# A state-space layer and expert block on eight cores: decayed C to GpSimd, last x and two roots to ScalarE, a shared step ahead of the last carried state

## The chip, the cores and the metric

One Trainium2 chip, all 8 cores. Each core takes one sequence of 512 tokens of 256 features, with the same weights. The time is the device time of the slowest core, in microseconds; an execution's own time is told beside the span, which runs from the first instruction to the last.

## The reference

For each sequence `x` (512 x 256, float32):

```python
y = layernorm(x) @ W_in                       # z | x, B, C | dt
x_, B, C = silu(causal_dwconv(xBC, 4 taps))
dt = softplus(dt + dt_bias)                   # 4 heads
# state-space scan of 4 heads of 128, state 64:
#   S_t = exp(-exp(A_log) dt_t) S_(t-1) + B_t (dt_t x_t)^T ;  y_t = C_t S_t + D x_t
yg = y * silu(z)
v = (yg * rsqrt(mean(yg*yg) + 1e-5) * norm_w) @ W_out
x = x + layernorm(v)
h = layernorm(x)
shared = (silu(h @ sh_gate) * (h @ sh_up)) @ sh_down      # 704 wide
routed = sum over 16 experts of comb[e] * ((silu(h @ g_e) * (h @ u_e)) @ d_e)   # 176 wide, 4 chosen
x = x + layernorm(routed + sigmoid(h @ sh_gate_w) * shared)
```

## The kernel before

Tokens lie in four quarters of 128 (`q`, QS = 4), two halves of two quarters (`i`, PAIR = 2). Each engine has its program written out by hand, and semaphores alone order them: an instruction that waits holds up all that stands behind it in its engine's queue. Engines are called by name in the text and PE (TensorE), DVE (VectorE), ACT (ScalarE), POOL (GpSimd) and SP (SyncE) in the rows.

*Ahead of the scan (0 to 27 us).* x is normalised and turned; W_in is loaded and split in a high and a low part (ScalarE the high, `high_win` L484, GpSimd the low, L384; VectorE the high part of z's columns, L721); TensorE makes z, x, B, C and dt in products of three matmuls (`three`, L1105). VectorE does the older taps of the convolution and the softplus of dt (L750 to L767) between them, ScalarE the exponential and logarithm in it (L516, L518). GpSimd waits for `a_lo` and then builds the masks of the decay (`masks`, L406), two of 512 columns a quarter.

*The scan.* For each quarter `q`: TensorE makes the log decays (`log_decay`, and `log_decay_from_start` for q from 1), ScalarE their exponentials (L525, L529), VectorE `xs` = x dt (`scale_x`, L781), `mix` (`decay_scores`, L790), `bw` = decayed B (`decay_b`, L798), `ce` = decayed C with `carry`, the decay over the quarter (`decay_c`, L809 and L810), and the state (`carry_on`, L821). TensorE turns x (`turn_x`), makes the part inside the quarter (`scan_inside`, L1263), the carried part (`scan_carried`, L1248) and the next state (`next_state`, L1286). VectorE adds D x (`skip_path`, L827; the product itself is GpSimd's `skip`, L412) and gates (`gate`, L836, makes `yg`). ScalarE squares `yg`, GpSimd adds the squares (L423, L428).

*Between the layers.* For each half `i`: `project_out` (L1303) for its two quarters and `sum_squares` (L1309) on TensorE; `out_stats` on VectorE ends in `ve1` (L859, L855); GpSimd takes the root by `pow` (`power_1`, L432); `residual` (L865) makes `x1`; `residual_stats` and `norm_stats` end in `ve2`; GpSimd takes the second root (`power_2`, L438) and then waits for `xn2_even_done`; `normalise` makes the even quarter on VectorE (L893) and the odd one on ScalarE (L587); `turn_x2` (L1320), `high_x2` (ScalarE, L591) and `low_x2` (VectorE, L897) turn and split it. Half 0 is done ahead of the last quarter's scan, half 1 amid the shared steps.

*The experts.* `STEPS` lists 6 chunks of the shared expert for the first token half, the same for the second, then the 22 routed chunks. A step `s` is `up` (gate and up products, six matmuls each, L1107 to L1109 or L1362), ScalarE's `silu_gate`, VectorE's `hidden` (L1013), ScalarE's `hidden_high` (L634), VectorE's `hidden_low` (L1026), and `down` (L1414 to L1416) two steps later. `after_up` and `amid_up` put other work behind a step or between its gate and up products. Weights come by SP's queue into three raw buffers (`load_raw`, which waits for `w_lo_done`), ScalarE makes their high part (`high_weights`, L573) and GpSimd the low one (`low_weights`, L416). EARLY is 6: the step at which the second half begins, with `route(1)` and the logits of the router (`turn_logits`, L1429) about it.

Of the kernel before, what the change touches and what calls it, by code (L numbers as in the profile page):

```python
# [117 lines left out]
def sandwich_kernel(nc, x, w_in, w_out, small_d, gates_w, moe_w, ident_d, causal_d, later_d, index_d, out):  # L118
# [44 lines left out]
    with whole:  # L163
# [40 lines left out]
        dt_y, dt_neg, dt_nabs, dt_e, dt_l, dt, a_dt = (  # L204
            alloc(n, [P, QS * HEADS]) for n in ("dt_y", "dt_neg", "dt_nabs", "dt_e", "dt_l", "dt", "a_dt"))
# [103 lines left out]
        with nc.Block() as block:  # L309
# [162 lines left out]
            def _(act):  # L472
# [109 lines left out]
                def normalise(i):  # L582

                    act.wait_ge(sem("shift2_done"), i + 1)
                    if i:
                        act.wait_ge(sem("t2_filled"), i)
                    nc.scalar.activation(xn2[:, 1, :], x1[:, i * PAIR + 1, :], ACT.Identity, bias=shift2[:], scale=rs2[:, 1:2]).then_inc(sem("xn2_odd_done"), 1)  # L587
# [100 lines left out]
            def _(dve):  # L688
# [111 lines left out]
                def decay_c(q):  # L800

                    dve.wait_ge(sem("cum_done"), q)
                    if q == 1:
                        dve.wait_ge(sem("silu_c_done"), 2)
                    if q >= 3:
                        dve.wait_ge(sem("y_filled"), q - 1)
                        dve.wait_ge(sem("state_done"), q - 1)
                    started = p_cum[:, 0:2 * P].rearrange("p (g l) -> p g l", g=2)
                    nc.vector.tensor_tensor(ce[q % 2][:], started.unsqueeze(2).to_broadcast([P, 2, 2, P]), c_act[:, :, tokens(q)].unsqueeze(1).to_broadcast([P, 2, 2, P]), ALU.mult).then_inc(sem("ce_done"), 1)  # L809
                    nc.vector.tensor_copy(carry[q % 2][:].unsqueeze(2), started[:, :, P - 1:P]).then_inc(sem("carry_done"), 1)  # L810

# [730 lines left out]
```

## Time and profile before

| what | us |
|---|---|
| median of 3 runs (lowest, highest) | 179.77 (179.76, 179.83) |
| the profiled execution's own time | 180.6 |
| span of its slowest core (4) | 178.8 |
| spans of the others | 176.7 to 178.7 |
| busy: TensorE, VectorE, ScalarE, GpSimd | 166.6, 110.4, 91.3, 85.9 |

The profile is of core 4 unless it says otherwise. A row of the timeline gives start and duration in us, engine, line, operation, the tiles written and read, shapes and count, and in brackets how long the engine had been idle and what ended it. Tiles go by their names in the program; all banks of PSUM are called `bank`.

### The profile page before, as it was taken

How to read it: one execution, taken by the hardware profiler on the slowest of the kernel's cores; microseconds unless marked ns; L12 is line 12 of the kernel's file. 1: busy time of each engine (PE TensorE's matmuls, PEld its weight loads, DVE VectorE, ACT ScalarE, POOL GpSimd, SP SyncE). 2: the span in 40 equal slices, each digit the busy share in tenths (PEclk: the TensorE clock that was granted, in tenths of full speed). 3: DMA queues.
4: the chain of work that ended last, by engine and by line, in shares of the span. 5: the costliest groups of instructions: out<-in, count | busy, mean ns of one | idle time of the engine just before them, and what ended most of it. 6: DMA issues, size and time to landing. Idle time of an engine off the chain costs nothing.

```text
span 178.8 us, 2929 instructions; the slowest of 8 cores (176.7 to 178.8 us)
## 1 busy us (share of the span) xinstructions
PE 166.6 (93%) x1033; PEld 145.6 (81%) x1033; DVE 110.4 (62%) x252; ACT 91.3 (51%) x165; POOL 85.9 (48%) x81
## 2 busy tenths in 40 slices
PE   5799999996889999999999999999999999999980
PEld 4477867995769989978878888888888888889980
DVE  0569997978748469746367765554444445545583
ACT  3375999843733543483246454444444444443331
POOL 7295599856559400074254654444444444440031
PEclk9999999999999999999999999999999999999996
DMA  5881700003323420024947799866666899530003
GB/s 118 185 248 15 252 4 0 2 0 88 105 49 88 99 80 0 2 58 70 309 127 187 197 181 134 192 199 214 165 154 148 125 167 90 153 62 4 0 0 117
DMA packets 11215, 19.61 MB, mean 110 GB/s; under 512 B 1840, under 2 KB 4784, under 8 KB 11200
## 3 DMA queue, kind: packets, MB, share of 16 engines
q1 hardware_dynamic: 10768, 19.27, 45.1%
q10 hardware_dynamic: 432, 0.15, 0.5%
q8 instruction: 8, 0.13, 0.3%
q14 instruction: 7, 0.06, 0.2%
HBM read 18.86 MB, written 0.56 MB: 109 GB/s over the span
## 4 chain that ended last, share of the span: by engine, by line
PE 59%; DVE 12%; DMA 9%; ACT 7%; issue 6%; SPq 3%; POOL 2%; POOLq 0%; DVEq 0%; ACTq 0%
PE bank L1107 12%; PE bank L1109 12%; PE bank L1108 11%; PE bank L1414 5%; PE bank L1415 5%; PE bank L1416 5%; DMA win_raw<-in_W_in 5%; DMA win_raw<-in_moe 3%; PE bank L1303 3%; SPq L347 2%; DVE bank L1013 2%; DVE conv L741 1%; ACT conv L507 1%; PE bank L1263 1%; POOL w_lo L416 1%
## 5 line engine op out<-in xcount | busy, mean ns | idle before, releaser
L416 POOL TENSOR_TENSOR w_lo<-win_raw,w_hi 128x768 fp32r<-128x768 f32 x15 | 27.7, 1847 | 35.3 <-ACT w_hi L573 34.7
L634 ACT ACTIVATE seg_hi<-bank 128x512 fp32r<-128x512 f32 (+2 forms) x36 | 18.1, 502 | 44.3 <-DVE bank L1013 44.2
L416 POOL TENSOR_TENSOR win_lo<-win_raw,win_hi 128x768 fp32r<-128x768 f32 (+1 forms) x13 | 23.4, 1804 | 24.7 <-ACT win_hi L573 24.1
L1026 DVE TENSOR_TENSOR seg_lo<-bank,seg_hi 128x512 fp32r<-128x512 f32 (+1 forms) x34 | 19.7, 581 | 16.9 <-ACT seg_hi L634 16.5
L1010 DVE TENSOR_TENSOR weighted<-bank,spread 128x512 f32<-128x512 f32 (+1 forms) x24 | 15.5, 647 | 22.4 <-ACT bank L624 22.2
L1107 PE MATMUL bank<-xt_hi,win_hi 128*128 128x512 f32 (+1 forms) x80 | 28.9, 361 | 0.4 <-DVE bank L1013 0.3
L1109 PE MATMUL bank<-xt_hi,win_lo 128*128 128x512 f32 (+1 forms) x80 | 28.4, 355 | 0.0
L1108 PE MATMUL bank<-xt_lo,win_hi 128*128 128x512 f32 (+1 forms) x80 | 28.3, 354 | 0.0
L1107 PE MATMUL bank<-xt_hi,w_hi 128*128 128x512 f32 (+1 forms) x74 | 26.0, 352 | 0.0
L1109 PE MATMUL bank<-xt_hi,w_lo 128*128 128x512 f32 (+1 forms) x74 | 25.8, 349 | 0.0
L1108 PE MATMUL bank<-xt_lo,w_hi 128*128 128x512 f32 (+1 forms) x74 | 25.8, 349 | 0.0
L1013 DVE TENSOR_TENSOR bank<-weighted,bank 128x512 f32<-128x512 f32 (+2 forms) x36 | 20.8, 577 | 5.7 <-ACT weighted L622 2.8
L624 ACT ACTIVATE bank<-bank 128x512 f32<-128x512 f32 (+1 forms) x24 | 13.2, 548 | 11.0 <-PE bank L1109 11.0
L1107 PEld LDWEIGHTS bank<-xt_hi,win_hi 128*128 128x128 f32 x80 | 15.0, 188 | 3.3 <-ACT b_tok L558 0.5
L1414 PE MATMUL bank<-w_hi,seg_hi 128*128 128x256 f32 x60 | 17.0, 283 | 0.0
L1109 PEld LDWEIGHTS bank<-xt_hi,win_lo 128*128 128x128 f32 x80 | 15.0, 188 | 2.3
L1416 PE MATMUL bank<-w_hi,seg_lo 128*128 128x256 f32 x60 | 16.9, 281 | 0.0
L1415 PE MATMUL bank<-w_lo,seg_hi 128*128 128x256 f32 x60 | 16.9, 281 | 0.0
L1108 PEld LDWEIGHTS bank<-xt_lo,win_hi 128*128 128x128 f32 x80 | 15.1, 188 | 1.7
L1109 PEld LDWEIGHTS bank<-xt_hi,w_lo 128*128 128x128 f32 x74 | 13.9, 188 | 1.9
L1107 PEld LDWEIGHTS bank<-xt_hi,w_hi 128*128 128x128 f32 x74 | 13.9, 188 | 1.6
L1108 PEld LDWEIGHTS bank<-xt_lo,w_hi 128*128 128x128 f32 x74 | 13.9, 188 | 1.5
(206 smaller groups left out, 348.8 us busy)
## 6 DMA issues: line engine op xcount, KB each, us to landing
win_raw<-in_moe SPq DMA_DIRECT2D x27, 384.0 KB, 4.1
spread<-comb_scratch SPq DMA_DIRECT2D x7, 256.0 KB, 6.8
spread<-comb_scratch SPq DMA_DIRECT2D x4, 224.0 KB, 4.9
spread<-comb_scratch SPq DMA_DIRECT2D x4, 192.0 KB, 6.4
spread<-comb_scratch SPq DMA_DIRECT2D x4, 160.0 KB, 4.2
x_in<-in_x SPq DMA_DIRECT2D x2, 256.0 KB, 4.9
win_raw<-in_W_in SPq DMA_DIRECT2D x2, 256.0 KB, 7.2
win_raw<-in_W_in SPq DMA_DIRECT2D x1, 512.0 KB, 9.2
```

The source lines that it names most:

```text
L416: nc.gpsimd.tensor_tensor(w_lo[slot_of(c)][:, w_cols(c)], raw[c % RAW_SLOTS][:, w_cols(c)], f32(w_hi[slot_of(c)][:, w_cols(c)]), ALU.subtr ...
L624: nc.scalar.activation(p_g[b][:, cols], p_g[b][:, cols], ACT.Silu).then_inc(sem("silu_g_done"), 1)
L634: nc.scalar.activation(h_hi[h_slot(s)][rows, cols], hidden_bank(s)[rows, cols], ACT.Copy).then_inc(sem("h_hi_done"), 1)
L1010: nc.vector.tensor_tensor(weighted[b][:, cols], p_g[b][:, cols], spread[r % SPREAD_SLOTS][:, cols], ALU.mult).then_inc(sem("weighted_done" ...
L1013: nc.vector.tensor_tensor(hidden_bank(s)[rows, cols], weighted[b][rows, cols], hidden_bank(s)[rows, cols], ALU.mult).then_inc(sem("hidden_ ...
L1026: nc.vector.tensor_tensor(dst, hidden_bank(s)[rows, cols], f32(h_hi[h_slot(s)][rows, cols]), ALU.subtract).then_inc(sem("h_lo_done"), 1)
L1107: nc.tensor.matmul(dst, lh, rh, start=start, stop=False)
L1108: nc.tensor.matmul(dst, lh, rl, start=False, stop=False)
L1109: return nc.tensor.matmul(dst, ll, rh, start=False, stop=stop)
L1414: nc.tensor.matmul(dst, hh[:, tokens(q)], hi, start=(s == (0, EARLY)[q // PAIR] and q % PAIR == 0), stop=False, skip_group_check=True)
L1415: nc.tensor.matmul(dst, hh[:, tokens(q)], lo, start=False, stop=False, skip_group_check=True)
L1416: last = nc.tensor.matmul(dst, hl[:, tokens(q)], hi, start=False, stop=(s in (EARLY - 1, FIRST_ROUTED - 1, LAST_HALVES[q // PAIR][1])), sk ...
```

## The change

`decay_c` goes from VectorE to GpSimd; ScalarE's exponential is now written to SBUF (`started`), from which the state takes its factor, so that the `carry` copies go. The scaling of the last quarter's x goes to ScalarE, in four instructions. For half 0 the two roots are taken on ScalarE as exp(-0.5 ln(v)), with two small constants, and both quarters are normalised on VectorE; half 1 keeps `pow` and ScalarE's odd quarter. Several of VectorE's operations take other forms. `w_o` is scaled at the head of GpSimd's queue, `skip(3)` stands between the first two `low_weights`, and GpSimd no longer waits while half 0 is normalised. On TensorE shared step 1 goes ahead of the output projections of quarters 2 and 3, with the last carried state between its gate and up products; `down_all(EARLY - 2)` goes from ahead of step EARLY to between its products, ahead of the logits. `hidden_low(1)` goes ahead of `residual(1)`.

```diff
 # GpSimd
+nc.gpsimd.memset(eps[:], LN_EPS)
+nc.gpsimd.memset(eps_sq[:], LN_EPS * LN_EPS)
...
+def scale_w_o():
+    pool.wait_ge(sem("dt_nabs_done"), 1)
+    pool.wait_ge(sem("wo_loaded"), 16)
+    pool.wait_ge(sem("small_loaded"), 16)
+    nc.gpsimd.tensor_tensor(w_o[:], w_o[:], over(norm_col, D_MODEL), ALU.mult).then_inc(sem("w_o_done"), 1)
...
+def decay_c(q):
+    pool.wait_ge(sem("cum_done"), q)
+    if q == 1:
+        pool.wait_ge(sem("silu_c_done"), 2)
+    if q >= 3:
+        pool.wait_ge(sem("y_filled"), q - 1)
+    nc.gpsimd.tensor_tensor(ce[q % 2][:], started[q % 2][:].unsqueeze(2).to_broadcast([P, 2, 2, P]), c_act[:, :, tokens(q)].unsqueeze(1).to_broadcast([P, 2, 2, P]), ALU.mult).then_inc(sem("ce_done"), 1)
...
+def power_2():
+    pool.wait_ge(sem("ve2_done"), 1)
     nc.gpsimd.tensor_tensor(rs2[:], ve2[:], power[:, 0:PAIR], ALU.pow).then_inc(sem("rs2_done"), 1)
+    pool.wait_ge(sem("xn2_even_done"), 2)
...
+scale_w_o()
 for q in range(QS):
     masks(q)
...
 skip(0)
+decay_c(1)
 skip(1)
-pool.wait_ge(sem("wo_loaded"), 16)
-nc.gpsimd.tensor_tensor(w_o[:], w_o[:], over(norm_col, D_MODEL), ALU.mult).then_inc(sem("w_o_done"), 1)
 skip(2)
-skip(3)
 squares(0)
 squares(1)
-power_1(0)
+decay_c(2)
 low_weights(0)
-power_2(0)
+skip(3)
 low_weights(1)
+decay_c(3)
 low_weights(2)
 squares(2)
 squares(3)
 low_weights(3)
-power_1(1)
+power_1()
 low_weights(4)
-power_2(1)
+power_2()
 low_weights(5)
 # ScalarE
 def decay_from_start(q):
     act.wait_ge(sem("cum_filled"), q)
-    nc.scalar.activation(p_cum[:, 0:2 * P], p_cum[:, 0:2 * P], ACT.Exp).then_inc(sem("cum_done"), 1)
+    if q >= 3:
+        act.wait_ge(sem("ce_done"), q - 2)
+        act.wait_ge(sem("state_done"), q - 1)
+    nc.scalar.activation(started[q % 2][:], p_cum[:, 0:2 * P].rearrange("p (g l) -> p g l", g=2), ACT.Exp).then_inc(sem("cum_done"), 1)
...
+def out_scale():
+    act.wait_ge(sem("ve1_done"), 1)
+    nc.scalar.activation(log_v1[:], ve1[:], ACT.Ln, bias=eps_sq[:]).then_inc(sem("log_v1_done"), 1)
+    act.wait_ge(sem("log_v1_done"), 1)
+    nc.scalar.activation(rs1[:], log_v1[:], ACT.Exp, scale=-0.5).then_inc(sem("rs1_done"), 1)
+
+def norm_scale():
+    act.wait_ge(sem("mv2_done"), 1)
+    nc.scalar.activation(log_v2[:].unsqueeze(2), mv2[:, :, 1:2], ACT.Ln, bias=eps[:]).then_inc(sem("log_v2_done"), 1)
+    act.wait_ge(sem("log_v2_done"), 1)
+    nc.scalar.activation(rs2[:], log_v2[:], ACT.Exp, scale=-0.5).then_inc(sem("rs2_done"), 1)
...
+def scale_last_x():
+    q = QS - 1
+    act.wait_ge(sem("tok_filled"), QS)
+    act.wait_ge(sem("y_filled"), q - 1)
+    act.wait_ge(sem("state_filled"), q - 1)
+    for h in range(HEADS):
+        last = nc.scalar.activation(xs[q % 2][:, h, :], p_tok[:, h * P:(h + 1) * P], ACT.Copy, scale=dt[:, q * HEADS + h:q * HEADS + h + 1])
+    last.then_inc(sem("xs_done"), 1)
...
 decay_from_start(2)
+out_scale()
+scale_last_x()
+norm_scale()
 decay(3)
-normalise(0)
 decay_from_start(3)
 high_x2(0)
 # VectorE
-nc.vector.tensor_scalar(dt_neg[:], dt_y[:], -1.0, None, ALU.mult).then_inc(sem("dt_step"), 1)
-dve.wait_ge(sem("dt_step"), 3)
-nc.vector.tensor_tensor(dt_nabs[:], dt_y[:], dt_neg[:], ALU.min).then_inc(sem("dt_nabs_done"), 1)
+nc.vector.scalar_tensor_tensor(dt_nabs[:], dt_y[:], -1.0, dt_y[:], ALU.mult, ALU.min).then_inc(sem("dt_nabs_done"), 1)
...
     last.then_inc(sem("mv1_done"), 1)
-    square_mean(i)
     dve.wait_ge(sem("mv1_done"), i + 1)
-    dve.wait_ge(sem("sse_done"), i + 1)
-    nc.vector.scalar_tensor_tensor(ve1[:].unsqueeze(2), sse[:].unsqueeze(2), LN_EPS, mv1[:, :, 1:2], ALU.mult, ALU.add).then_inc(sem("ve1_done"), 1)
...
     dve.wait_ge(sem("sq_filled"), (i + 1) * PAIR)
+    if i == 0:
+        nc.vector.scalar_tensor_tensor(ve1[:].unsqueeze(2), p_sq[i].unsqueeze(2), LN_EPS / D_INNER, mv1[:, :, 1:2], ALU.mult, ALU.add).then_inc(sem("ve1_done"), 1)
+        return
+    nc.vector.tensor_scalar(p_sq[i], p_sq[i], 1.0 / D_INNER, LN_EPS, ALU.mult, ALU.add).then_inc(sem("sse_done"), 1)
+    dve.wait_ge(sem("sse_done"), 1)
+    nc.vector.scalar_tensor_tensor(ve1[:].unsqueeze(2), p_sq[i].unsqueeze(2), LN_EPS, mv1[:, :, 1:2], ALU.mult, ALU.add).then_inc(sem("ve1_done"), 1)
...
 def normalise(i):
+    dve.wait_ge(sem("mv2_done"), i + 1)
     dve.wait_ge(sem("rs2_done"), i + 1)
-    nc.vector.scalar_tensor_tensor(shift2[:], mv2[:, 1, 0:1], -1.0, rs2[:, 1:2], ALU.mult, ALU.mult).then_inc(sem("shift2_done"), 1)
     if i:
+        nc.vector.scalar_tensor_tensor(shift2[:], mv2[:, 1, 0:1], -1.0, rs2[:, 1:2], ALU.mult, ALU.mult).then_inc(sem("shift2_done"), 1)
         dve.wait_ge(sem("t2_filled"), i)
-    nc.vector.tensor_scalar(xn2[:, 0, :], x1[:, i * PAIR, :], mv2[:, 0, 0:1], rs2[:, 0:1], ALU.subtract, ALU.mult).then_inc(sem("xn2_even_done"), 1)
+    norm_quarter(i, 0).then_inc(sem("xn2_even_done"), 1)
+    if i == 0:
+        norm_quarter(i, 1).then_inc(sem("xn2_odd_done"), 1)
+
+def norm_quarter(i, j):
+    return nc.vector.scalar_tensor_tensor(xn2[:, j, :], x1[:, i * PAIR + j, :], mv2[:, j, 0:1], rs2[:, j:j + 1].to_broadcast([P, D_MODEL]), ALU.subtract, ALU.mult)
...
 decay_scores(1)
-decay_c(1)
...
 carry_on(1)
-decay_c(2)
 residual(0)
...
 normalise(0)
-scale_x(3)
 decay_scores(3)
 low_x2(0)
 skip_path(2)
 carry_on(2)
-decay_c(3)
 gate(2)
...
 hidden(1)
+hidden_low(1)
 residual(1)
-hidden_low(1)
 # TensorE
 def rest_of_scan():
-    scan_carried(QS - 1)
     for q in range(PAIR, QS):
         project_out(q)
...
-after_up = {0: rest_of_scan, EARLY + 2: lambda: mark(0), EARLY + 5: spread_first, FIRST_ROUTED: lambda: mark(1)}
-amid_up = {EARLY: turn_logits, EARLY + 4: turn_comb}
+after_up = {1: rest_of_scan, EARLY + 2: lambda: mark(0), EARLY + 5: spread_first, FIRST_ROUTED: lambda: mark(1)}
+def end_first_half():
+    down_all(EARLY - 2)
+    turn_logits()
+
+amid_up = {1: lambda: scan_carried(QS - 1), EARLY: end_first_half, EARLY + 4: turn_comb}

 for s in range(LAST_WHOLE + 1):
     if s == EARLY:
         route(1)
-        down_all(s - 2)
     up(s, amid_up.get(s))
```

## Rows read from the trace of the kernel before

**Rows 1.** The page: its head, and the chain that ended last by engine (section 4).
```profile
span 178.8 us, 2929 instructions; the slowest of 8 cores (176.7 to 178.8 us)
...
PE 59%; DVE 12%; DMA 9%; ACT 7%; issue 6%; SPq 3%; POOL 2%; POOLq 0%; DVEq 0%; ACTq 0%
```

**Rows 2.** Busy time by stage, core 4; the first line names the columns.
```profile
core 4: us, PE busy (x) PEld busy (x) DVE busy (x) ACT busy (x) POOL busy (x), PEclk, DMA share, GB/s
...
27.00:41.00 14.00, 13.56 (x97) 11.91 (x95) 11.71 (x28) 10.35 (x15) 11.61 (x13) 1.00 0.00 1
41.00:54.00 13.00, 10.53 (x67) 8.70 (x65) 9.11 (x24) 6.71 (x11) 7.55 (x9) 1.00 0.33 83
...
100.00:165.00 65.00, 65.00 (x381) 57.18 (x380) 33.62 (x52) 29.89 (x48) 27.80 (x16) 1.00 0.69 144
```

**Rows 3.** Timeline of TensorE, 42 to 67 us: start, duration, in brackets the idle before.
```profile
42.70 0.67 PE L1286 MATMUL bank<-xs,bw 128*64 128x128 f32 x8 [0.44 <-DVE bw L798]
...
44.26 0.66 PE L1320 MATMUL bank<-ident,xn 128*128 128x128 f32 x4 [0.90 <-DVE xs L781]
...
48.04 1.13 PE L1248 MATMUL bank<-ce,state 128*128 128x256 f32 x4 [0.50 <-DVE ce L809]
...
51.52 1.97 PE L1303 MATMUL bank<-w_o,yg 128*128 128x256 f32 x8 [0.62 <-DVE yg L836]
...
61.32 0.60 PE L1320 MATMUL bank<-ident,xn 128*128 128x128 f32 x4
...
66.22 0.43 PE L1429 MATMUL bank<-ident,logit_rows 36*128 36x36 f32 x4
```

**Rows 4.** Timeline of VectorE, softplus of dt.
```profile
16.50 0.17 DVE L754 TENSOR_SCALAR dt_neg<-dt_y 128x16 f32<-128x16 f32 x1
```

**Rows 5.** Timeline of ScalarE, 16 to 44 us.
```profile
16.92 0.22 ACT L516 ACTIVATE dt_e<-dt_nabs 128x16 f32<-128x16 f32 x1 [1.79 <-DVE dt_nabs L756]
...
37.92 0.37 ACT L529 ACTIVATE bank<-bank 128x256 f32<-128x256 f32 x1 [0.32 <-PE bank L1201]
...
43.31 0.60 ACT L587 ACTIVATE xn<-x,shift,rs 128x256 f32<-128x256 f32 x1 [0.91 <-DVE shift L890]
```

**Rows 6.** Timeline of VectorE, 38 to 44 us.
```profile
38.53 0.16 DVE L855 SCALAR_TENSOR_TENSOR ve<-sse,mv 128x2 f32<-128x2 f32 x1
38.88 0.61 DVE L821 SCALAR_TENSOR_TENSOR state<-state,carry,bank 128x128 f32<-128x128 f32 x2 [0.18 <-PE bank L1286]
...
40.06 0.87 DVE L865 SCALAR_TENSOR_TENSOR x<-bank,rs,x_in 128x256 f32<-128x256 f32 x2
...
43.12 0.16 DVE L890 SCALAR_TENSOR_TENSOR shift<-mv,rs 128x1 f32<-128x1 f32 x1 [0.48 <-POOL rs L438]
43.20 0.41 DVE L893 TENSOR_SCALAR xn<-x,mv,rs 128x256 f32<-128x256 f32 x1
```

**Rows 7.** Timeline of GpSimd, 19 to 42 us.
```profile
19.90 1.04 POOL L406 TENSOR_TENSOR seg_hi<-causal,a_hi 128x512 fp32r<-128x512 f32 x1 [3.48 <-DVE a_lo L767]
...
30.11 1.90 POOL L448 TENSOR_TENSOR w_o<-w_o,small 128x1024 f32<-128x1024 f32 x1
...
38.77 0.70 POOL L432 TENSOR_TENSOR rs<-ve,power 128x2 f32<-128x2 f32 x1 [1.58 <-DVE ve L855]
39.44 1.82 POOL L416 TENSOR_TENSOR w_lo<-win_raw,w_hi 128x768 fp32r<-128x768 f32 x1
```

**Rows 8.** Timeline of VectorE, 54 to 63 us.
```profile
54.50 0.68 DVE L855 SCALAR_TENSOR_TENSOR ve<-sse,mv 128x2 f32<-128x2 f32 x1
...
62.59 0.69 DVE L897 TENSOR_TENSOR xt_lo<-bank,xt_hi 128x512 fp32r<-128x512 f32 x1 [0.84 <-ACT xt_hi L591]
```

**Rows 9.** Timeline of GpSimd, 53 to 56 us.
```profile
53.34 1.83 POOL L416 TENSOR_TENSOR win_lo<-win_raw,win_hi 128x768 fp32r<-128x768 f32 x1
```

**Rows 10.** Timeline of VectorE, core 0, about 12 us.
```profile
12.02 0.71 DVE L721 CAST win_hi<-win_raw 128x1024 fp32r<-128x1024 f32 x1
```

**Rows 11.** GpSimd's groups, core 0, below 11.9 us and 12.6 to 13.4 us.
```profile
L384 POOL TENSOR_TENSOR win_lo<-win_raw,win_hi 128x512 fp32r<-128x512 f32 x1 | 1.3, 1298 | 0.0
...
L384 POOL TENSOR_TENSOR win_lo<-win_raw,win_hi 128x512 fp32r<-128x512 f32 x1 | 1.7, 1737 | 0.0
```

More of the change, by code:

```diff
@@ L203, in sandwich_kernel @@
         dt_rows = alloc("dt_rows", [2 * HEADS, SEQ])
-        dt_y, dt_neg, dt_nabs, dt_e, dt_l, dt, a_dt = (
-            alloc(n, [P, QS * HEADS]) for n in ("dt_y", "dt_neg", "dt_nabs", "dt_e", "dt_l", "dt", "a_dt"))
+        dt_y, dt_nabs, dt_e, dt_l, dt, a_dt = (
+            alloc(n, [P, QS * HEADS]) for n in ("dt_y", "dt_nabs", "dt_e", "dt_l", "dt", "a_dt"))
         a_hi = alloc("a_hi", [P, QS * HEADS], F32R)
@@ L215, in sandwich_kernel @@
         ce = [alloc(f"ce{i}", [P, 2, 2, P]) for i in range(2)]
-        carry = [alloc(f"carry{i}", [P, 2]) for i in range(2)]
+        started = [alloc(f"started{i}", [P, 2, P]) for i in range(2)]
         state = alloc("state", [P, 2, P])
@@ L222, in sandwich_kernel @@
         sq_sum = [alloc(f"sq_sum{i}", [P, P]) for i in range(2)]
-        st1 = alloc("st1", [P, PAIR, 6]); mv1 = alloc("mv1", [P, PAIR, 2]); sse = alloc("sse", [P, PAIR])
-        ve1 = alloc("ve1", [P, PAIR]); rs1 = alloc("rs1", [P, PAIR])
+        st1 = alloc("st1", [P, PAIR, 6]); mv1 = alloc("mv1", [P, PAIR, 2])
+        ve1 = alloc("ve1", [P, PAIR]); rs1 = alloc("rs1", [P, PAIR]); log_v1 = alloc("log_v1", [P, PAIR])
         offset = alloc("offset", [P, QS])
@@ L227, in sandwich_kernel @@
         st2 = alloc("st2", [P, PAIR, 6]); mv2 = alloc("mv2", [P, PAIR, 2])
-        ve2 = alloc("ve2", [P, PAIR]); rs2 = alloc("rs2", [P, PAIR]); shift2 = alloc("shift2", [P, 1])
+        log_v2 = alloc("log_v2", [P, PAIR]); ve2 = alloc("ve2", [P, PAIR]); rs2 = alloc("rs2", [P, PAIR]); shift2 = alloc("shift2", [P, 1])
         xn2 = alloc("xn2", [P, PAIR, D_MODEL])
@@ L580, in squares, with normalise @@
                     nc.scalar.activation(ysq[q % 2][:], yg[q % 2][:], ACT.Square).then_inc(sem("ysq_done"), 1)
[L582 to L587, printed above, removed]
+                def out_scale():
[16 more added lines that the diff above has]
+                    last.then_inc(sem("xs_done"), 1)
+                def normalise():
+                    act.wait_ge(sem("shift2_done"), 1)
+                    act.wait_ge(sem("t2_filled"), 1)
+                    nc.scalar.activation(xn2[:, 1, :], x1[:, PAIR + 1, :], ACT.Identity, bias=shift2[:], scale=rs2[:, 1:2]).then_inc(sem("xn2_odd_done"), 1)
                 def high_x2(i):
@@ L667, in _ @@
                     if s == EARLY - 4:
-                        normalise(1)
+                        normalise()
                     if s == EARLY - 3:
@@ L798, in decay_b @@
                     nc.vector.tensor_tensor(bw[q % 2][:], by_head(p_seg[q % 2][:])[:, :, P - 1:P].to_broadcast([P, HEADS, STATE]), b_tok[:, q, :].unsqueeze(1).to_broadcast([P, HEADS, STATE]), ALU.mult).then_inc(sem("bw_done"), 1)
[L800 to L810, printed above, removed]
                 def carry_on(q):
@@ L818, in carry_on @@
                     dve.wait_ge(sem("y_filled"), q + 1)
-                    dve.wait_ge(sem("carry_done"), q)
+                    dve.wait_ge(sem("cum_done"), q)
                     for g in range(2):
-                        last = nc.vector.scalar_tensor_tensor(state[:, g, :], state[:, g, :], carry[q % 2][:, g:g + 1], p_state[:, g * P:(g + 1) * P], ALU.mult, ALU.add)
+                        last = nc.vector.scalar_tensor_tensor(state[:, g, :], state[:, g, :], started[q % 2][:, g, P - 1:P], p_state[:, g * P:(g + 1) * P], ALU.mult, ALU.add)
                     last.then_inc(sem("state_done"), 1)
@@ L883, in norm_stats, with normalise @@
                     last.then_inc(sem("mv2_done"), 1)
+                    if i:
+                        dve.wait_ge(sem("mv2_done"), i + 1)
+                        nc.vector.tensor_scalar(ve2[:].unsqueeze(2), mv2[:, :, 1:2], LN_EPS, None, ALU.add).then_inc(sem("ve2_done"), 1)
+                def normalise(i):
                     dve.wait_ge(sem("mv2_done"), i + 1)
-                    nc.vector.tensor_scalar(ve2[:].unsqueeze(2), mv2[:, :, 1:2], LN_EPS, None, ALU.add).then_inc(sem("ve2_done"), 1)
-                def normalise(i):
                     dve.wait_ge(sem("rs2_done"), i + 1)
-                    nc.vector.scalar_tensor_tensor(shift2[:], mv2[:, 1, 0:1], -1.0, rs2[:, 1:2], ALU.mult, ALU.mult).then_inc(sem("shift2_done"), 1)
                     if i:
+                        nc.vector.scalar_tensor_tensor(shift2[:], mv2[:, 1, 0:1], -1.0, rs2[:, 1:2], ALU.mult, ALU.mult).then_inc(sem("shift2_done"), 1)
                         dve.wait_ge(sem("t2_filled"), i)
-                    nc.vector.tensor_scalar(xn2[:, 0, :], x1[:, i * PAIR, :], mv2[:, 0, 0:1], rs2[:, 0:1], ALU.subtract, ALU.mult).then_inc(sem("xn2_even_done"), 1)
+                    norm_quarter(i, 0).then_inc(sem("xn2_even_done"), 1)
[3 more added lines that the diff above has]
+                    return nc.vector.scalar_tensor_tensor(xn2[:, j, :], x1[:, i * PAIR + j, :], mv2[:, j, 0:1], rs2[:, j:j + 1].to_broadcast([P, D_MODEL]), ALU.subtract, ALU.mult)
                 def low_x2(i):
@@ L1196, in log_decay_from_start @@
                     else:
-                        pe.wait_ge(sem("carry_done"), q - 1)
+                        pe.wait_ge(sem("cum_done"), q - 1)
                     for g in range(2):
@@ L1394, in up @@
                     else:
-                        pe.wait_ge(sem("carry_done"), QS - 1)
+                        pe.wait_ge(sem("cum_done"), QS - 1)
                     gate_or_up(p_u[b], U_OFF).then_inc(sem("u_filled"), 1)
```

20 lines of the change are left out of this document (6 added, 14 removed).

## The prediction

> **What bounds the kernel now.** The page first: the slowest core spans 178.8 us and the chain that ended last lies 59% on TensorE and 12% on VectorE [rows 1]. Then the table of stages: from 100 to 165 us TensorE is busy all of the time, and from 27 to 41 us 13.56 of 14, but from 41 to 54 us only 10.53 of 13 [rows 2]. So 2.5 us can be had where the scan of the last two token quarters hands over to the experts' first steps. TensorE's timeline says what it waits for there [rows 3]: 0.44 us for `bw` (L798), 0.90 for the last `xs` (L781), 0.50 for `ce` (L809), 0.62 for `yg` (L836). All four are VectorE's work; VectorE has one queue, and the first token half's normalisation stands in it ahead of them. What the page calls TensorE-bound behind 54 us keeps its length, so a microsecond saved before it is saved at the end, unless a later wait takes it.
>
> **The change, part by part.** I use the clock of the trace before; what all engines have gained by then is added at the end.
>
> *Softplus.* `dt_neg` (L754, starts 16.50) and L756 (0.21 later) become one instruction [rows 4]. ScalarE had sat idle 1.79 us for that result [rows 5], and the chain that ended last runs through its next instructions. Gain 0.20 us, carried by every engine. Between nothing (another wait stands beside it) and 0.21 I take 0.20, since ScalarE waits for nothing else there.
>
> *w_o scaled at the head of GpSimd's queue.* 1.90 us [rows 7] goes into the 3.48 us that GpSimd idles before the first mask [rows 7]. It is hidden if W_out has landed by 16.7; if not, the masks come up to 1 us late, which the hole that its removal leaves behind `skip` takes up. Two more memsets are hidden at the start. Cost 0; bounds 0 and +0.3.
>
> *Decayed C on GpSimd.* A mask of the same size and kind takes 1.04 us [rows 7], so I price each `decay_c` at 1.04 (VectorE's took 0.68, at 0.60 a turn). q=1 is ready about 30.4, TensorE wants it at 32.5. q=2: ScalarE ends `cum` at 37.92 + 0.37 = 38.29 [rows 5], GpSimd runs 38.36 to 39.40, TensorE wants it at 40.14. Both hidden. The `carry` copies (0.06 a turn) vanish. If 4-D operands made it 2 us, q=2 would be 0.3 late.
>
> *First two roots by logarithm on ScalarE.* `ve1` is ready at 38.69 now (0.16 from 38.53) and `pow` takes 0.70 [rows 6, 7]. Now one VectorE instruction fewer stands ahead: ready 38.50. Ln and Exp at 0.22 each [rows 5] with a hand-over of about 0.03 give `rs1` at 38.98. `residual(0)` then starts behind the state at 39.40 (38.88, two turns of 0.26, without `ce` and `carry`) instead of 40.06 [rows 6]: 0.66 earlier. The residual takes 0.87 and its statistics as long as now, so `mv2` is ready at 41.45; Ln and Exp give `rs2` at 41.96 in place of about 43.08. `bw` (2), which TensorE waits for at 42.70 [rows 3], comes at 41.84: TensorE does it at 42.1, gap gone.
>
> *Last x on ScalarE.* Four instructions of 128 columns. With two operands by pointer 256 columns take 0.60 us, without 0.37 [rows 5]; so each is between 0.27 and 0.5, the four 1.1 to 2.0. From 39.45 (turned x) they end by 40.6 to 41.45, ahead of `mv2`. The `xs` that TensorE waited for until 44.26 [rows 3] is then three microseconds early. I take 1.5 us, at no cost.
>
> *The recast normalisation.* Here is the price that matters. Before, GpSimd was held still (it waited for `xn2`) while VectorE normalised: L893 in 0.41 us [rows 6]. Now it runs on: `decay_c(2)` to 39.40, `low_weights(0)` 1.82 [rows 7] to 41.2, `skip(3)` to 42.17, `low_weights(1)` right behind. VectorE wants two `scalar_tensor_tensor` of 256 with both inputs in SBUF at 41.98. What that does is in the trace: at 54.50 the L855 of two elements, inputs in SBUF, took 0.68 us in place of 0.16 and ended at 55.18 [rows 6, 8], just as GpSimd's subtraction (53.34 + 1.83 = 55.17) ended [rows 9]. On core 0 the cast of L721, from 12.02 in 0.71 us [rows 10], got in between two GpSimd subtractions and the second took 1737 ns, not 1298 [rows 11]. So the one that waits gets in when the other's instruction ends, and the other then waits in its turn. I take it so: the even quarter goes at 42.17 to 42.5, `low_weights(1)` next, until 44.31, and the odd quarter ends at 44.58.
> The Trainium skill, SBUF — State Buffer, section "Who interferes with whom", says that a VectorE instruction with two SBUF inputs contends with a GpSimd instruction that reads SBUF, and that the loser blocks for the whole instruction. By that rule the recast doesn't free the two engines of one another, and the sum is the one below; were it not so, the sum would be that of the first rival. On core 4, rows 8 and 9 agree.
>
> *From there to the projections.* Odd quarter 44.58; TensorE turns it to 44.95, ScalarE and VectorE split it (0.60, 0.69), meanwhile `mix` 45.2, scan inside 45.25 to 46.1, first shared step 46.1 to 47.9 (before, scan inside and this step filled the 2.62 us from 44.92 to 47.54, where the wait for `ce` began [rows 3]: 0.9 and 1.7). Now the second step's gate half (six matmuls, 0.7) stands ahead of the carried state, its other half behind: 1.4 us of work in place of the 0.50 and 0.62 us of waiting. Carried state 48.6 to 49.5, second half of the step to 50.1, two projections of 1.8 each: the fourth ends at 53.7, with the 0.20 of softplus 53.5. Before it ended at 51.52 + 1.97 = 53.49 [rows 3]. So even, but with 1.4 us of the experts' work already done.
>
> *The second token half.* Does that 1.4 us survive? Its normalisation starts from the fourth projection. The collision of [rows 8] goes (`ve1` now reads PSUM, 0.52 us), but `residual(1)` stands behind `hidden_low(1)`, and I find it at +2.43 us behind the projection against +2.51; `rs2` about 0.3 earlier. TensorE wants the turned half at +6.45 where it wanted it at 61.32, +7.83 [rows 3], so its slack is used up: `low_x2(1)`, at 62.59 before [rows 8], ends at +9.0 in place of +9.8. With the down-projection put behind the gate half and the logits turned sooner (66.22 before [rows 3]) the step behind it starts about 1.05 us sooner relative to the projection, of the 1.4 plus 0.3 that would be had without that chain. Bounds 0.6 and 1.7; I take 1.05.
>
> Sum: 0.0 - 1.05, so about 1.0 us faster. Span 178.8 to 177.8. The profiled execution stands at 180.6 us (1.8 around its span) and the median of the runs shown at 179.77; I take the difference from the median: **178.75 us**.
>
> **The rivals.**
> *Both quarters pass at once* (0.27). VectorE's two instructions are back to back, and it may not let go between them; no row shows two such instructions against a waiting GpSimd. Then the odd quarter ends at 42.85, 1.73 us sooner, and TensorE runs from 42 to 54 without a gap: 1.05 + 1.75 = 2.8 faster, 177.0.
> *VectorE comes a little late* (0.16). It beats `low_weights(1)` by about 0.2 to 0.3 us. If the four scalings of x or Ln and Exp take 0.3 us longer, the even quarter waits for `low_weights(1)` (to 44.0) and the odd one for `decay_c(3)`: the odd ends at 45.4, 0.8 behind my forecast: 179.5. Against it: the ends of ScalarE's work above.
> *Slower: GpSimd keeps VectorE out until its own queue runs dry* (0.16). `skip(3)`, `low_weights(1)`, `decay_c(3)` and `low_weights(2)` are ready one behind another to about 46.8; held so long, the odd quarter ends at 47.4, 2.8 late: 1.75 us slower, 181.5. It turns slower than before once the odd quarter ends behind about 45.6. For it: nothing stops GpSimd any more. Against it: rows 10 and 11, where it let VectorE in.
> That a part does nothing it says (Ln and Exp fetching a function table, say) I take into the last two: both functions already stand under one table at 17 us.
>
> **How the numbers follow.** My case has 0.41. Its time alone is 178.2 to 179.3. The range reaches from the first rival to beyond the second, leaving out the slower one: 176.7 to 180.1. This kernel's measurement can tell about 0.2%, 0.36 us. Faster: nearly all of my case (0.39), 0.27, and 0.06 of the late case, 0.72. Same: 0.02 and 0.07, 0.09. Slower: 0.16 and 0.03, 0.19.
>
> **What would show it.** In the trace after: `dt_nabs` 0.2 us sooner; L809's work under GpSimd at about 1.04 us, with TensorE no longer waiting for it; `residual(0)` near 39.2; the two normalising instructions on VectorE, the first about 0.5 us long and the second about 2 us, ending with GpSimd's `w_lo`; TensorE idle near 43 to 45 for `xn2` and nowhere else before 54; the collision at 54.5 gone. If both quarters take under 0.6 us, the first rival is right; if the first takes 2 us, the second. I would be wrong altogether if TensorE waits anew for `ce`, or if its wait for the second half's `xt_lo` grows past a microsecond.

## The result, and the profile after

The changed kernel takes 179.44 us in the median against 179.81 for the one before on the same chip. The ratio is 0.997, with a 95% interval of 0.996 to 0.9981: 0.5 us faster, where the prediction had said 1.0. One of the 20 executions, at 196.56 us, was in a slower state of the chip that any kernel can meet, and the ratio compares the means of the others, which is why it gives 0.5 us where the medians lie 0.37 apart. The profiled execution took 179.05 us.

First the page: its head, the granted clock in 40 slices (one slice is 4.4 us), and the chain that ended last.

```profile
span 177.3 us, 2930 instructions; the slowest of 8 cores (175.1 to 177.3 us)
...
PEclk9999999999699999999999999999999999999999
...
PE 70%; DVE 10%; issue 6%; DMA 4%; ACT 3%; POOL 3%; SPq 2%; POOLq 0%; DVEq 0%; ACTq 0%
```

Against [rows 1] the chain is now TensorE's to 70%. One slice, about 44 to 49 us, has a 6 in the clock; before, none had. Span and mean granted clock of each core say how many cores this is true of:

```profile
core 0: 175.1 us, clock 0.993
core 1: 177.0 us, clock 0.990
core 2: 177.3 us, clock 0.990
core 3: 177.1 us, clock 0.983
core 4: 175.6 us, clock 0.992
core 5: 175.5 us, clock 0.993
core 6: 175.4 us, clock 1.000
core 7: 176.7 us, clock 0.985
```

The whole-span clock tells the groups apart by a few thousandths only (0.992 and more, 0.990 and less); the spans do it by more than 1 us (175.1 to 175.6 and 176.7 to 177.3), and so does the stage from 41 to 54 us, where cores 1, 2, 3 and 7 were granted 0.87 and the others 1.00. I read both groups: core 4, the core of the rows before, which kept its clock, and core 2, which didn't. TensorE of core 4:

```profile
41.92 0.41 PE L1349 MATMUL bank<-ident,xn 128*128 128x128 f32 x2 [0.17 <-DVE xn L926]
43.77 0.44 PE L1349 MATMUL bank<-ident,xn 128*128 128x128 f32 x2 [1.44 <-DVE xn L926]
44.42 1.13 PE L1292 MATMUL bank<-mix,xs 128*128 128x128 f32 x8 [0.21 <-issue]
...
47.52 1.02 PE L1277 MATMUL bank<-ce,state 128*128 128x256 f32 x4
...
49.09 3.61 PE L1332 MATMUL bank<-w_o,yg 128*128 128x256 f32 x16
...
64.35 0.44 PE L1458 MATMUL bank<-ident,logit_rows 36*128 36x36 f32 x4 [0.31 <-ACT logit_rows L680]
```

The four waits of [rows 3] are gone; one of 1.44 us for `xn` has come, between the turning of the even and of the odd quarter, and 0.31 for the logits. All four projections now run in one piece. VectorE of core 4, with the first half's residual, the two normalising instructions as one group of 2.55 us, and the second half's residual and low part:

```profile
38.45 0.87 DVE L890 SCALAR_TENSOR_TENSOR x<-bank,rs,x_in 128x256 f32<-128x256 f32 x2
...
41.17 2.55 DVE L926 SCALAR_TENSOR_TENSOR xn<-x,mv,rs 128x256 f32<-128x256 f32 x2 [0.36 <-ACT rs L610]
...
55.10 0.87 DVE L890 SCALAR_TENSOR_TENSOR x<-bank,rs,x_in 128x256 f32<-128x256 f32 x2
...
61.04 0.69 DVE L930 TENSOR_TENSOR xt_lo<-bank,xt_hi 128x512 fp32r<-128x512 f32 x1 [0.32 <-ACT xt_hi L629]
```

GpSimd beside it (`ce` is decayed C):

```profile
37.43 1.27 POOL L423 TENSOR_TENSOR ce<-started,c_act 128x512 f32<-128x512 f32 x1 [1.18 <-ACT started L547]
...
40.44 1.05 POOL L414 TENSOR_TENSOR xd<-conv,small 128x512 f32<-128x512 f32 x1
41.44 1.99 POOL L433 TENSOR_TENSOR w_lo<-win_raw,w_hi 128x768 fp32r<-128x768 f32 x1
43.39 1.45 POOL L423 TENSOR_TENSOR ce<-started,c_act 128x512 f32<-128x512 f32 x1
```

Read the two together: VectorE's pair starts at 41.17 and is held by `skip(3)` to 41.49. `low_weights(1)` then takes 1.99 us, not the 1.83 of its neighbours (held by the even quarter); the odd quarter waits for its end at 43.43; and `decay_c(3)`, 1.27 us unhindered, takes 1.45. Each passes when the other's instruction ends.

ScalarE of core 4, first root and last x:

```profile
37.58 0.29 ACT L602 ACTIVATE log_v<-ve,eps_sq 128x2 f32<-128x2 f32 x1 [0.23 <-DVE ve L880]
37.91 0.20 ACT L604 ACTIVATE rs<-log_v 128x2 f32<-128x2 f32 x1
38.49 1.14 ACT L618 ACTIVATE xs<-bank,dt 128x128 f32<-128x128 f32 x4 [0.38 <-PE bank L1270]
```

Now core 2, the slowest. The same lines of TensorE:

```profile
43.84 0.47 PE L1349 MATMUL bank<-ident,xn 128*128 128x128 f32 x2 [1.45 <-DVE xn L926]
44.48 2.04 PE L1292 MATMUL bank<-mix,xs 128*128 128x128 f32 x8 [0.18 <-issue]
...
49.00 1.03 PE L1277 MATMUL bank<-ce,state 128*128 128x256 f32 x4
```

and its stretches of 1 us (busy, granted clock):

```profile
core 2: us, PE busy (x), PEclk, DMA share, GB/s
...
42.00:43.00 1.00, 0.39 (x2) 1.00 0.79 240
43.00:44.00 1.00, 0.17 (x1) 1.00 0.43 157
44.00:45.00 1.00, 0.82 (x4) 0.56 0.13 15
45.00:46.00 1.00, 1.00 (x7) 0.50 0.90 292
46.00:47.00 1.00, 1.00 (x7) 0.50 0.22 86
47.00:48.00 1.00, 1.00 (x8) 0.74 0.00 0
48.00:49.00 1.00, 1.00 (x11) 1.00 0.48 99
```

Behind the wait the granted clock stood at half (1.2 GHz, not 2.4) until about 47.5: eight matmuls of L1292 took 2.04 us, not 1.13, and the carried state starts 4.52 us behind their start where core 4 needs 3.10. 1.4 us were lost, after the same wait (1.45 and 1.44 us).

### The profile page after: what moved, and what is told of

It is laid out like the page before. It is cut to its first block, busy times and chain, and to the rows that moved or that the text cites. A ratio compares the mean times of both kernels' runs of the same rounds, so it can differ in the third digit from the quotient of the medians.

```text
span 177.3 us, 2930 instructions; the slowest of 8 cores (175.1 to 177.3 us)
## 1 busy us (share of the span) xinstructions
PE 167.4 (94%) x1033; PEld 147.1 (83%) x1033; DVE 109.4 (62%) x242; ACT 92.4 (52%) x172; POOL 88.8 (50%) x84
## 4 chain that ended last, share of the span: by engine, by line
PE 70%; DVE 10%; issue 6%; DMA 4%; ACT 3%; POOL 3%; SPq 2%; POOLq 0%; DVEq 0%; ACTq 0%
PE bank L1136 13%; PE bank L1138 12%; PE bank L1137 12%; PE bank L1445 5%; PE bank L1444 5%; PE bank L1443 5%; PE bank L1332 4%; PE bank L1150 4%; DMA win_raw<-in_moe 3%; PE bank L1292 2%; DVE bank L1042 2%; SPq L347 2%; DVE xn L926 1%; POOL win_lo L433 1%; PE bank L1178 1%
```

## The experiments

Three questions: is it the alternation of VectorE and GpSimd that makes the wait; is it the wait that lowers the clock, and what does each cost; what do the order of TensorE and the other parts bring. The first four runs shared a chip on which the kernel before took 181.03 us, the next four one with 179.81, the last four one with 179.93; every kernel is compared with those.

**Hold GpSimd** between `skip(3)` and `low_weights(1)`:

```diff
 skip(3)
+pool.wait_ge(sem("xn2_odd_done"), 1)
 low_weights(1)
```

> The kernel after, with GpSimd held still ahead of low_weights(1) until VectorE has normalised the odd quarter. Theory (the odd quarter waits 1.4 us for the port that low_weights(1) holds, and TensorE's clock falls behind that wait on some cores): the two normalising instructions take 0.9 us together in place of 2.54, TensorE waits under 0.3 us for xn2, the granted clock is 1.00 from 41 to 54 us on every core, and the spans are about 173.5 to 174.5 us (the undisturbed cores of the kernel after have 175.4, less 1.4): 3 to 4 us faster than before. Rival (TensorE's 1.4 us are spent waiting anyway, for mix or the carried state): spans of 175 us and over, and the clock still falls on some cores.

178.26 us, ratio 0.9852 (0.9834 to 0.987): 2.7 us faster than before, where I had expected 3 to 4. On core 2, from a repeat of it (below, GpSimd held), VectorE's pair:

```profile
41.05 1.00 DVE L927 SCALAR_TENSOR_TENSOR xn<-x,mv,rs 128x256 f32<-128x256 f32 x2 [0.36 <-ACT rs L611]
```

and TensorE's waits:

```profile
41.80 0.74 PE L1350 MATMUL bank<-ident,xn 128*128 128x128 f32 x4 [0.16 <-DVE xn L927]
...
49.69 0.67 PE L1333 MATMUL bank<-w_o,yg 128*128 128x256 f32 x2 [0.37 <-DVE yg L862]
```

The pair takes 1.00 us, not 2.54; TensorE turns all four blocks at once; all eight cores keep a clock of 1.00 from 41 to 54 us. A wait of 0.4 us for `yg` comes new. GpSimd stands still for 0.76 us and nobody waits for its work. Against each chip's kernel before, the held kernel is 1.5% faster where the change without the hold brought 0.3: the alternation, with the clock behind it, costs more than the rest of the change brings.

The new wait has a row behind it as well. The hold makes GpSimd's queue later, and `low_weights(2)` now meets `offset`, an instruction of two elements that `yg` stands behind in VectorE's queue:

```profile
45.15 1.83 POOL L433 TENSOR_TENSOR w_lo<-win_raw,w_hi 128x768 fp32r<-128x768 f32 x1
45.53 1.47 DVE L895 TENSOR_TENSOR offset<-mv,rs 128x2 f32<-128x2 f32 x1
```

In the changed kernel without the hold `offset` takes 0.15 us. Here it ends as the subtraction does, on all eight cores (1.47 to 1.49 us): a second collision of the same kind, which the hold brings about.

What the wait and the clock cost each can be counted from the start of the softplus to the end of the projections: 36.94 to 36.96 us on the four cores of the changed kernel that kept their clock, 38.37 to 38.54 on the four that did not, 36.02 to 36.07 on the eight of the held one. So the wait costs 0.9 us and the clock another 1.4 to 1.6.

**Keep TensorE at work in the wait**: six matmuls of 512 columns between the turning of the even and the odd quarter, into a bank that is overwritten unread. The work is additional.

```diff
+if i == 0 and j == 1:
+    for _ in range(6):
+        nc.tensor.matmul(bank[7][:], rows_r[0][:], seg_hi[:, 0, :], start=True, stop=True)
```

> The kernel after, with six matmuls of 512 columns whose result nothing reads between the turning of the even and the odd quarter: TensorE works through the wait. Theory (the clock falls because of TensorE's idle stretch): VectorE still takes 2.54 us for its two instructions, but the clock stays at 1.00 on every core, all spans are 175.0 to 176.0 and the time is about 1.5 us below the kernel after's, near 177.8. Rival (the clock falls for another reason, as GpSimd and VectorE at work together): granted clocks of 0.983 to 0.99 stay on some cores and the time is the kernel after's or up to 0.2 us longer.

179.26 us, ratio 0.9893 (0.9869 to 0.9916). TensorE of core 2:

```profile
43.37 1.65 PE L1349 MATMUL bank<-seg_hi,rows_r 128*128 128x512 f32 x6
45.09 0.44 PE L1352 MATMUL bank<-ident,xn 128*128 128x128 f32 x2
45.74 1.13 PE L1292 MATMUL bank<-mix,xs 128*128 128x128 f32 x8 [0.21 <-issue]
```

The odd quarter is as late as before (pair 2.58 us), but TensorE does not stand still, the clock stays at 1.00 on all eight cores, and L1292 takes 1.13 us. Against its own chip's kernel before, the changed kernel stands at 0.997 and, below, 0.9993, this one at 0.9893: work that computes nothing makes it 0.8 to 1.0% faster. The next kernel (old order), on the same chip and with the wait of 1.44 us left in, had the low clock on seven of eight cores. What lowers the clock is TensorE's standing still, not a late result.

**The changed kernel with TensorE's old order**, and **the kernel before with the new order alone** (the `after_up` and `amid_up` tables and `rest_of_scan` of the diff, undone or done):

```diff
-after_up = {1: rest_of_scan, ...
-amid_up = {1: lambda: scan_carried(QS - 1), EARLY: end_first_half, EARLY + 4: turn_comb}
+after_up = {0: rest_of_scan, ...
+amid_up = {EARLY: turn_logits, EARLY + 4: turn_comb}
```

> The kernel after with TensorE's order of before (carried state, projections and sums ahead of the second shared step; down-projection ahead of step EARLY). Theory (the second shared step fills the waits for the carried state and the last gated quarter): TensorE waits about 1 us more between 45 and 54 us, and the time is 0.8 to 1.6 us above the kernel after's. Rival (the waits had gone by the offload alone, the order adds nothing): within 0.3 us of the kernel after.

> The kernel before with TensorE's new order alone. Theory: the waits of 0.50 us for ce and 0.62 for yg are filled by the second shared step, and little of it is lost in the second half's chain: 0.6 to 1.2 us faster than before. Rival (the order pays only together with the offload, as VectorE's queue ends the second half's normalisation as late as before): within 0.4 us of before.

Old order: 180.48 us, ratio 0.9974 (0.996 to 0.9988), with 0.87 from 41 to 54 us on seven of eight cores and a wait of 0.41 to 0.50 us for `yg` on five of the eight. I had expected it 0.8 to 1.6 us above the changed kernel; by the ratios it is level with it or a little below. New order alone: 180.13 us, 0.9956 (0.994 to 0.9972), clock 1.00 on all. So the order alone is worth 0.8 us (0.44% of 180), and the other parts without it 0.5. Together they should be worth 1.3; the changed kernel shows 0.5 and 0.1, on other chips. The low clock comes with the changed engines, whatever TensorE's order, and not with the order alone; that it hides what the order brings the times can't show, since the kernels stood on different chips. The traces do, counted from the start of the softplus to the turning of the logits. That takes 49.72 to 49.79 us in the kernel before and 48.86 to 48.91 with the new order alone (cores 4 to 7, at a clock of 1.00 from 22 to 34 us): 0.9 sooner. On cores with the low clock it takes 49.97 to 50.21 us in the changed kernel and 50.14 to 50.46 with the old order (cores 4 to 7, which were granted 0.95 to 0.96 from 22 to 34 us): of the 0.9 at most 0.5 is left.

**The changed kernel once more**, on the second chip.

> The kernel after itself, unchanged, beside the others on this chip. Theory (clock falls behind the wait for the odd quarter): granted clock below 1 from 41 to 54 us on some of the cores and not on all, time 0.3 to 0.6 us below before and 1 to 2.5 us above the kernel with the hold. Rival (the hold's gain was the chip's, not the edit's): within 0.5 us of the kernel with the hold.

179.68 us, ratio 0.9993 (0.9982 to 1.0004): no difference from the kernel before that can be told, where I had expected 0.3 to 0.6 us. Seven of eight cores had 0.87 from 41 to 54 us; core 6 alone kept 1.00 and spans 175.0 us, the others 176.4 to 177.4. Four cores were hit in the one profiled execution and seven in the other, and in both the slowest was one of them. The executions without a trace say the same: in the 30 of both chips that the ratios rest on, the slowest core's whole-span clock was 0.990 or less, and in the 23 of the held kernels on the second and third chip no core's was under 0.991.

**Normalise by `tensor_scalar`** (one SBUF operand and two scalars in place of a second broadcast operand):

```diff
-nc.vector.scalar_tensor_tensor(xn2[:, j, :], x1[...], mv2[:, j, 0:1], rs2[:, j:j + 1].to_broadcast([P, D_MODEL]), ALU.subtract, ALU.mult)
+nc.vector.tensor_scalar(xn2[:, j, :], x1[...], mv2[:, j, 0:1], rs2[:, j:j + 1], ALU.subtract, ALU.mult)
```

> The kernel after with the two normalising instructions as tensor_scalar (two operands by pointer, one tensor read) in place of scalar_tensor_tensor with the root spread over 256 columns. Theory (both forms wait for GpSimd's instruction to end): the pair again takes about 2.5 us, the first one a little less, and the time is the kernel after's within 0.3 us: the recast neither causes nor avoids the wait. Rival (a form that reads one tensor passes GpSimd): the pair takes 0.8 us, and the time is that of the kernel with the hold.

179.1 us, ratio 0.9957 (0.9943 to 0.9972). VectorE of core 2:

```profile
41.09 2.27 DVE L926 TENSOR_SCALAR xn<-x,mv,rs 128x256 f32<-128x256 f32 x2 [0.37 <-ACT rs L610]
```

The form with one SBUF operand is held as well, 2.27 us against 2.54: both forms alternate with GpSimd, and most of the difference is what the recast itself costs (0.79 against 1.00 us with GpSimd held, below). I had expected the changed kernel's time within 0.3 us; it is 0.6 us faster than that one on the same chip. TensorE's wait is 1.31 us, not 1.44, and three of eight cores had the low clock in the profiled execution, not seven. How much of the 0.6 each of these makes is open.

**`skip(3)` behind `low_weights(1)`**, one execution:

```diff
-skip(3)
 low_weights(1)
+skip(3)
```

> The kernel after with skip(3) behind low_weights(1) and not ahead of it: VectorE then asks while low_weights(1) runs, about 1.1 us ahead of its end. Theory (the one that waits gets in when the other's instruction ends, one each): the pair spans about 2.5 us as before, but split another way: the even quarter ends about 1.4 us after it was asked for, skip(3) runs, the odd one ends at 2.5 us; TensorE waits about 1 us for the even and 0.9 for the odd one. Rival (GpSimd keeps VectorE out until its queue runs dry, my slower rival): the pair spans over 4 us. Second rival (VectorE keeps the port for two instructions in a row): the pair spans 1.7 us.

178.76 us. GpSimd of core 2:

```profile
38.54 3.60 POOL L433 TENSOR_TENSOR w_lo<-win_raw,w_hi 128x768 fp32r<-128x768 f32 x2
42.10 1.22 POOL L414 TENSOR_TENSOR xd<-conv,small 128x512 f32<-128x512 f32 x1
43.29 1.45 POOL L423 TENSOR_TENSOR ce<-started,c_act 128x512 f32<-128x512 f32 x1
```

and TensorE:

```profile
42.57 0.41 PE L1349 MATMUL bank<-ident,xn 128*128 128x128 f32 x2 [0.95 <-DVE xn L926]
43.66 0.44 PE L1349 MATMUL bank<-ident,xn 128*128 128x128 f32 x2 [0.68 <-DVE xn L926]
```

The even quarter now gets in when the subtractions end (42.14), the odd one when `xd` does (43.32), which is lengthened to 1.22 us from 1.04. That is alternation again, and neither of its rivals: VectorE's two never pass together, and GpSimd never takes two turns while VectorE waits. One core of eight had the low clock.

**Last x on VectorE again**, with GpSimd held:

```diff
-scale_last_x()            # ScalarE
+scale_x(3)                # VectorE, behind normalise(0)
```

> The kernel with the hold, but with the last quarter's x scaled on VectorE again, behind the normalisation as before. Theory: TensorE waits for xs ahead of the turning of the first half again, and mix (3), the scan inside and all behind it come 0.60 us later (VectorE's turn for 512 columns); 0.4 to 0.7 us slower than with the hold. Rival (ScalarE's four instructions gained nothing, since TensorE waits for other things there): within 0.2 us.

177.03 us, ratio 0.9845 (0.983 to 0.986). I had expected it 0.4 to 0.7 us slower than the held kernel, and it isn't (that one's ratio was 0.9852). Since the held kernel had run on another chip, both went once more onto one, with two more.

> The changed kernel with GpSimd held between skip(3) and low_weights(1) until the odd quarter is normalised, again, so that the next three stand beside it on one chip. What cost the time is the pair's 2.5 us and the clock that fell behind it: then the pair takes about 1.0 us, the granted clock stays at 1.00 from 41 to 54 us on all cores, and the time is 2.3 to 2.8 us under the kernel before (ratio 0.984 to 0.987). If the hold's gain came from the other chip alone, it is within 0.5 us of the changed kernel (ratio 0.994 to 0.999).

> The same with the last quarter's x scaled on VectorE again. My prediction had TensorE's wait of 0.9 us for xs go by this part. Where its place on ScalarE gains that, this kernel is 0.4 to 0.9 us slower than the held one beside it. Where VectorE's 1.07-us late xs only takes the place of ScalarE's late high_x2 and of the wait of 0.40 for yg, the two are within 0.3 us of one another: TensorE then waits about 1.1 us for xs and nothing for yg.

> The held kernel with the softplus in three VectorE instructions again (dt_neg by itself). By my term this makes every engine later by 0.20 us: dt_nabs starts 0.2 us later and the time is 0.20 us above the held one (0.0 to 0.25). The rival: GpSimd's masks or W_in's arrival set the end of that stage, then nothing moves behind 27 us and the times are equal.

> The held kernel with x on VectorE and with the normalisation of the first half written as tensor_scalar, one operand from SBUF and two scalars. With GpSimd held the form costs nothing: the pair takes 0.8 us in place of 1.0 and TensorE waits 0.1 to 0.2 us less for xs, so the time is 0 to 0.2 us under that of h2_x_on_dve. If scalar_tensor_tensor was the faster form, the pair is longer and the time above.

| kernel | us | ratio (interval) |
|---|---|---|
| GpSimd held | 177.04 | 0.9846 (0.9818 to 0.9874) |
| the same, last x on VectorE | 177.06 | 0.9845 (0.9812 to 0.9878) |
| held, softplus in three steps | 177.46 | 0.9848 (0.982 to 0.9877) |
| held, x on VectorE, `tensor_scalar` | 176.94 | 0.9819 (0.9795 to 0.9843) |

With x on VectorE, TensorE of core 2 shows the exchange:

```profile
42.86 0.66 PE L1350 MATMUL bank<-ident,xn 128*128 128x128 f32 x4 [1.07 <-DVE xs L818]
```

It waits 1.07 us for `xs` and no more for `yg`, and the time is the same: counted from the softplus, the projections end after 36.09 to 36.13 us on the eight cores, against 36.02 to 36.07 in the held kernel. So once GpSimd is held ScalarE's four instructions bring 0.05 us. `offset` has a part in that: it takes 1.47 us in the held kernel and 0.67 here. What the four instructions bring where GpSimd doesn't hold `offset` up was not tried. The clock stays at 1.00 here too, with a wait of 1.07 us. The `tensor_scalar` form cuts the pair to 0.79 us and that wait to 0.87; its time is the lowest of all, 0.1 us under the next, which the intervals don't separate, but the traces do: the projections end after 35.88 to 35.90 us, 0.2 sooner. The softplus undone adds an instruction and 0.21 us ahead of `dt_nabs`; the times leave open whether that is 0.0 or 0.4 at the end, and in the traces the projections end after 36.29 to 36.34 us, 0.27 later than in the held kernel.

## Why the prediction was right, and where it was not

On the cores that kept their clock the steps came almost as written. The arrival of x and of W_in moves the start of every core (the softplus starts at 15.34 to 16.98 us on the eight cores of the kernel before, at 15.49 to 15.81 after), so I count from the softplus (`dt_neg` at 16.50 before [rows 4], `dt_nabs` at 15.75 in core 4 after, so 0.75 earlier) and add 0.75 to the times of core 4 after. The softplus's 0.20 is taken off the forecasts:

| step | forecast | measured |
|---|---|---|
| residual(0), softplus included | 0.86 earlier | 40.06 to 39.20: 0.86 |
| odd quarter normalised | 44.38 | 43.72 + 0.75 = 44.47 |
| last carried state | 48.4 | 47.52 + 0.75 = 48.27 |
| projections end | 53.5 | 49.09 + 3.61 + 0.75 = 53.45 (before 53.49) |
| residual(1), behind the projections | +2.43 | 55.10 - 52.70 = +2.40 |
| `low_x2(1)` ends | +9.0 | 61.73 - 52.70 = +9.03 |
| logits, against before | 1.05 sooner | 12.73 to 11.65: 1.08 |

So my likeliest case, in which VectorE and GpSimd hold each other off in turn, holds in its place and its size (2.55 us for the pair), on all eight cores; the Trainium skill's rule (SBUF — State Buffer, "Who interferes with whom"), that the loser blocks for a whole instruction, agrees with these rows (VectorE gets in at 41.49 and 43.43). The first rival (both pass at once), the late VectorE and the slower case are refuted by the rows of GpSimd and by the swapped kernel. The collision at 54.5 [rows 8] is gone: `ve` took 0.16 us.

*Terms off in size, all hidden.* `decay_c` took 1.27 us on GpSimd where I said 1.04 (why is open; the mask's two operands are spread by broadcast as well), Ln 0.29 where I said 0.22, Exp 0.20, the four scalings of x 1.14 where I took 1.5.

*The step that failed* is "turns it to 44.95 ... meanwhile scan inside 45.25 to 46.1": I had TensorE idle for its new wait and then going on at full rate. I priced the wait and not what it does to the clock. On four cores (seven in the repeat) that cost 1.4 us more, and the time is the slowest core's. So the 179.44 lies outside the 178.2 to 179.3 that I gave my case by itself; it lies in the range because that was drawn wide enough for a rival which did not come. Keeping TensorE at work or taking the wait away gave the clock back on all cores: that is shown. My list of what would prove me wrong had new waits in it, but nothing on the clock behind one.

*A gain that I had not named* makes up for part of this. From the first matmul of `spread_first` to the last of all TensorE stands in no wait on core 3; before, then after:

```profile
77.47 0.47 PE L1443 MATMUL bank<-comb_hi,first_expert 128*128 128x512 f32 x1 [0.31 <-DVE comb_lo L988]
...
172.22 0.28 PE L1416 MATMUL bank<-win_hi,seg_lo 128*128 128x256 f32 x1
```

```profile
77.69 0.47 PE L1472 MATMUL bank<-comb_hi,first_expert 128*128 128x512 f32 x1 [0.34 <-DVE comb_lo L1017]
...
171.85 0.28 PE L1445 MATMUL bank<-win_hi,seg_lo 128*128 128x256 f32 x1
```

That is 94.75 us before and 94.16 after, the same 565 records. With waits subtracted the eight cores need 94.75 to 94.95 before and 94.15 to 94.44 after; the changed kernel with the old order 94.15 to 94.43, the kernel before with the new order 94.73 to 94.98. So matmuls back to back run 0.6% closer together with the changed engines and tiles, and not by TensorE's order. Core 4 to its last matmul (173.40 before, 170.38 + 0.75 after) then adds up: 0.04 to the projections, 1.08 to the logits, 0.12 and 0.76 by the pace, and 0.27 for a wait at 90 us that some cores have in either kernel: 2.27 us, of which a core with the low clock gives 1.4 back. Without that wait the sum for a core with the low clock is 0.04 + 1.08 + 0.12 + 0.76 - 1.4, so 0.6 us, and 0.5 was measured. That forecast (1.0) and result (0.5) lie so near one another is partly luck: a loss of 1.4 and a gain of 0.9, both unforeseen, nearly cancel. What makes the pace is open: several small tiles (`eps`, `dt_neg`, `started`) shift the addresses of all behind them, and with `dt_neg` back in the held kernel the cores need 94.25 to 94.48 against 94.15 to 94.43 without; that was not tried by itself.

*The claim for the last x* (a wait of 0.90 saved) is worth 0.05 us once GpSimd is held, since a wait of 0.4 us for `yg`, behind `offset` held by GpSimd, and the path behind it take its place. What it is worth in the changed kernel itself, where `xs` would come behind the late odd quarter, was not tried.

## What to carry to other kernels

When a change lets GpSimd run on beside VectorE work in SBUF, count one GpSimd instruction of waiting for each VectorE instruction, and put the hold or the long instruction where nobody waits. A hold shifts all that stands behind it in GpSimd's queue, so look for the collision that it makes new. A new idle stretch on TensorE costs its length and may cost the clock behind it: look at the granted clock by stage and by core, not over the whole span, before a gain is booked. On eight cores a disturbance that hits some of them sets the time.

## What the runs showed of the hardware that was not expected

- After 1.44 to 1.45 us of TensorE idle, ending between 43.4 and 45.6 us, the granted clock fell to 0.50 for about 3 us on some cores (4 and 7 of 8 in two executions of the changed kernel, 7 with the old order, 3 with a wait of 1.31 us) and not on others whose waits are alike to 0.02 us. Where the wait was split in 0.95 and 0.68 us it fell on one core. In the kernels whose longest wait there was 0.4, 0.87, 0.90 or 1.07 us, and in the filled one, it fell on none. What separates the cores of one run is open.
- On the first chip the granted clock was 0.81 from about 22 to 34 us on cores 0 to 3 with TensorE busy all of that time, with the kernel before's engines as with the changed ones. So a low clock isn't always the mark of an idle TensorE. Row of the kernel before with the new order, core 0:

```profile
24.00:26.00 2.00, 2.00 (x9) 0.81 0.00 0
```

- VectorE and GpSimd alternate instruction by instruction, also for a VectorE form with a single SBUF tensor operand (2.27 us for a pair that takes 0.79 unhindered) and for one of two elements (`offset`, 1.47 us against 0.15).
